# A graph network on one core: scatters by source in groups of four columns instead of seven, dealt out anew over six stages

### Which function is being tuned?

```python
edge_index = jnp.stack([src, dst])
x = _layernorm(x + _L0_gnn_ref(x, edge_index, edge_attr_4, ...))   # attention, sums by dst, batch norm
x = _layernorm(x + _L1_gnn_ref(x, edge_index, edge_weight, ...))   # two graph convolutions, sums by dst
x = _layernorm(x + _L2_gnn_ref(x, edge_index, edge_weight, ...))   # own part and neighbours' part, sums by dst
x = _layernorm(x + _L3_gnn_ref(x, edge_index, edge_weight, ...))   # sums by src

def _L3_gnn_ref(input, edge_index, edge_vals, weight, bias):
    support = jnp.matmul(input, weight)
    dst, src = (edge_index[0], edge_index[1])
    messages = support[src] * edge_vals[:, None]
    output = jax.ops.segment_sum(messages, dst, num_segments=input.shape[0])
    return output + bias
```

### What does the change do?

A group holds four columns (`SC_EACH`), not seven, and the shares are given in groups of four. In columns the shares were 28, 28, 70, 14, 140 and 112, and are now 32, 32, 64, 8, 128 and 128; in groups they were 4, 4, 10, 2, 20 and 16, and are now 8, 8, 16, 2, 32 and 32. The total is 392 columns both times, in 56 groups before and 98 after. The staging buffers shrink with the group.

```diff
@@ -61,7 +61,7 @@
 ACCW = F + 12
 DEN, DEG, ABOVE = F, F + HEADS, F + HEADS + 1
 ATT = 2 * HEADS + 1
-SC_EACH = 7
+SC_EACH = 4
 TINY = 1e-30
@@ -2068,7 +2068,7 @@
         rec = held.sb("rec", [P, TILES_PAD, REC_SRC])
         acc = held.sb("acc", [P, NT + 1, ACCW])
 
-        shares = (4, 4, 10, 2, 20, 16)
+        shares = (8, 8, 16, 2, 32, 32)
         assert sum(shares) * SC_EACH == EC
```

### What did one profiled run look like?

The page is one execution under the profiler, slowest core; times in us unless marked ns, Lnnn a source line. Parts: engine busy times, 40 slices in busy tenths (PEclk is TensorE's granted clock), DMA queues, the critical chain, the costliest instruction groups (busy, mean ns, idle before and its releaser), DMA issues. The chain is left out here.

```text
span 4136.7 us, 68983 instructions
## 1 busy us (share of the span) xinstructions
PE 2919.2 (71%) x12429; PEld 1618.0 (39%) x12430; DVE 2573.6 (62%) x4950; ACT 1769.8 (43%) x3868; POOL 2873.9 (69%) x2928
## 2 busy tenths in 40 slices
PE   7688811588888667666557766866788891887878
PEld 6455500356666244444334444332222240222224
DVE  9799915667777674444544445656667761666665
ACT  1122200466666553444334444324555550555554
POOL 7777777477666467777777777776777765777760
PEclk8899955799999885667756677988999995999999
DMA  3222101566666163333343333326777711677763
GB/s 112 85 91 91 58 9 33 174 176 176 172 172 172 37 151 101 102 103 104 103 134 104 104 104 102 75 55 174 205 203 204 203 60 50 192 204 201 207 182 115
DMA packets 211011, 527.37 MB, mean 127 GB/s; under 512 B 63735, under 2 KB 71039, under 8 KB 210493
## 3 DMA queue, kind: packets, MB, share of 16 engines
q0 software_dynamic: 157600, 413.73, 35.5%
q1 hardware_dynamic: 53314, 112.45, 8.9%
HBM read 482.49 MB, written 43.49 MB: 127 GB/s over the span
## 5 line engine op out<-in xcount | busy, mean ns | idle before, releaser
L1545 PE MATMUL g_part<-g_rows,g_hot 128*128 x3328 | 1506.6, 591 | 612.6 <-SPq L1459 524.0
L1527 DVE TENSOR_TENSOR k_acc<-k_acc,g_part 128x256 f32 (+1 forms) x1664 | 921.5, 554 | 728.8 <-PE g_part L1545 595.3
L1545 PEld LDWEIGHTS g_part<-g_rows,g_hot 128*128 128x128 f32 x3328 | 705.2, 232 | 1413.8 <-issue 1351.0
L1480 ACT ACTIVATE g_rows<-g_rows,k_rec 128x256 f32<-128x256 f32 (+1 forms) x1176 | 680.7, 579 | 829.2 <-DMA g_rows<-x_scaled_w,g_index 277.0
L1496 POOL DMA_INDIRECT g_rows<-x,g_index x784 | 763.7, 974 | 279.0 <-issue 170.2
L1159 POOL DMA_INDIRECT at_rows<-h_table,at_index x392 | 412.7, 1053 | 215.8 <-issue 110.8
L1184 ACT ACTIVATE at_rows<-at_rows,gat_att 128x128 f32<-128x128 f32 x1176 | 386.5, 391 | 213.4 <-PE at_part L1214 175.2
L1496 POOL DMA_INDIRECT g_rows<-x_scaled_w,g_index x392 | 379.8, 969 | 130.6 <-issue 94.4
L1496 POOL DMA_INDIRECT g_rows<-hidden_scaled,g_index x392 | 378.1, 964 | 125.3 <-issue 85.2
L631 POOL DMA_INDIRECT edges_by_dst<-fr_records,f_dst_slots x392 | 376.7, 961 | 119.5 <-issue 116.8
L1210 PE MATMUL at_part<-at_rows,at_hot 128*128 x832 | 356.1, 510 | 108.1 <-SPq L1148 85.2
(11 more groups left out here) (400 smaller groups left out, 3540.2 us busy)
## 6 DMA issues: line engine op xcount, KB each, us to landing
f_rows<-low_rows SPq DMA_DIRECT2D x28, 896.0 KB
x<-n_out SPq DMA_DIRECT2D x75, 256.0 KB, 4.6
n_x<-x SPq DMA_DIRECT2D x50, 256.0 KB, 3.9
g_rows<-x,g_index POOLq DMA_INDIRECT x784
f_x_in<-in_x SPq DMA_DIRECT2D x25, 256.0 KB, 2.8
h_table<-f_h SPq DMA_DIRECT2D x25, 256.0 KB
gat_h_all<-h_table SPq DMA_DIRECT2D x5, 1280.0 KB, 18.6
n_x<-in_x SPq DMA_DIRECT2D x25, 256.0 KB
```

The lines of the kernel that those rows point to most:

```text
L1480: act.activation(rows[:, n, :], rows[:, n, :], ACT.Copy, scale=col(rec[:, :, R_W], g * BT + (h * BT + n))).then_inc(weighed, 1)
L1527: dve.tensor_tensor(here, here, part[u % RING][:, 0:width].unsqueeze(1), ALU.add).then_inc(added, 1)
L1545: pe.matmul(part[u % RING][:, 0:width], hot[:, u % (2 * HOTS), :], rows[:, bass.ds(place[n], 1), :].rearrange("p o f -> p (o f)"), start=T ...
```

### What were the times without the change?

| what | value |
|---|---|
| time, median of 3 runs (lowest to highest) | 4137.86 us (4134.91 to 4144.41) |
| time of the profiled execution | 4138.52 us |
| its span | 4136.7 us |
| TensorE busy | 2919.2 us (71%) |
| GpSimd (POOL) busy | 2873.9 us (69%) |
| VectorE (DVE) busy | 2573.6 us (62%) |
| ScalarE (ACT) busy | 1769.8 us (43%) |
| scatters by source under the node passes (L212) | 336 DMAs, 338.4 us busy, 129.0 us idle before them |
| scatters by source under the other two stages (L212) | 28 DMAs each |

### Did it help?

Change in run time: +0.26%.

The changed kernel takes 4150.26 us (median of 12 runs, 4144.99 to 4157.71), the kernel before 4140.57 us in the same runs (4134.91 to 4144.81): ratio 1.0026, 95% interval 1.0017 to 1.0035. It is slower by 10 us. The direction was forecast; of the 25 us that were forecast 15 are not there.

A forecast was written before the change was run, and what follows sets the result against it. GpSimd's stream of scatters was taken to bound the two long node passes, gcn_output and sage_output. The terms 34 - 6 - 3 = +25 us gave 4163 us, between 4154 and 4172 us.

The forecast's parts named there:

- That GpSimd's stream ends both long passes: In gcn_output and sage_output, GpSimd goes on scattering to 2793 and 3477 us while TensorE, VectorE and ScalarE stand idle.
- The stream of `sage_output`: In sage_output, 32 groups of four at 6.07 us take 194 us against 160: +34 us.
- What follows the stream: Between a stage's last scatter and the next stage: the prediction gave no term for any change here.
- The stream of `gcn_output`: In gcn_output, 32 groups of four at 6.17 us take 197 us against 203: -6 us.
- The two short shares: gat_output and gcn_hidden, ending close to their passes' own work: -3 us for the two together, an estimate.
- That the larger shares of the attention weights and the batch norm stay hidden: 4 columns and 4 groups more each, some 9 us, taken to be hidden under their VectorE and TensorE work.
- The way to the other side: A smaller group's copies and wait overlap its neighbours' issue, so its own cost isn't paid: about -3 us, 4135 us.

### Why the prediction missed: the sum left out GpSimd's DRAIN

**The forecast in short.** It was +25 us, 4163 us: +34 us for the stream of scatters in `sage_output`, -6 us for the one in `gcn_output`, -3 us for the two short shares (`gat_output` and `gcn_hidden`), nothing for all else. In the traces these terms are +35.15, -8.96 and -6.2 us; what follows the two long streams, which the forecast had at nothing, is -9.65 us, and all else -1.1 us. That makes +9.2 us, and the kernel took 9.7 us more. Of the 15.8 us between the forecast and the traces, 9.65 lie in what follows the streams.

**What made the kernel slower.** The stream of scatters bounds `sage_output`, and it grew from 159.85 to 195.0 us, with 16 columns and 16 groups more. The regrouping is what costs: with groups of seven kept and 126 columns under each of the third and fourth pass, the kernel took 4132.21 us, 9.9 us less than before (ratio 0.9976, 0.9966 to 0.9986); the changed kernel, with 128 columns under each and groups of four, takes 9.7 us more (ratio 1.0026). Both have a short DRAIN behind the streams (the instruction with which GpSimd closes a stage, more below), so it does not tell them apart. Between the two lie 28 more groups in the two passes at 0.83 us each, 23 us, and 4 more columns at 1.27 us, 5 us. In the traces the two streams of the changed kernel are 23.2 us longer together (194.2 and 195.0 us against 185.5 and 180.5), so some 5 us of that sum are missing; most of them are long single issues in the `gcn_output` stream of the kernel with groups of seven. The shorter shares of the first two passes give some 6 us back. The 0.83 us was isolated: 112 columns took 159.85 us in 16 groups and 169.85 us in 28.

**That GpSimd's stream ends both long passes: right.** TensorE, VectorE and ScalarE are idle in the stretches at 2770 and 3430 us in both traces, and each stage's end follows the last scatter.

**The stream of `sage_output`, forecast +34 us: right,** 35.15 us measured. A quiet group of four takes 5.88 us, from 1.27 us a column and 0.82 us a group. The forecast did not know the pause ahead of the 114th scatter, 1.9 us that the old share of 112 did not have; without it the growth would have been 33.3 us, so the closeness to 1 us is in part luck.

**What follows the stream, not in the sum at all: the step that failed.** The sum took the time between a stage's last scatter and the next stage as fixed, without giving a reason. It fell from 11.83 to 4.12 us in `sage_output` and from 6.72 to 4.78 us in `gcn_output`, 9.7 us together, of which the closing DRAIN of GpSimd, for which every engine waits, accounts for 7.8 and 1.0 us; in `gcn_output` the other 1.0 us lies ahead of the DRAIN, where GpSimd waits for the last scatter to land. In the streams of scatters by source that DRAIN takes 0.083 us for each scatter since the last DRAIN, up to 112 scatters (9.19 us); a longer stream pauses ahead of the 114th scatter, and the DRAIN then pays only for what exceeds 112 (1.35 us for 128, 2.33 us for 140). The pause costs about 1.9 us (2.19 us of idleness where 0.30 us is usual), the DRAIN 9.19 us for 112. The old share of `sage_output`, 112 columns, had the longest closing DRAIN of all shares of scatters by source. That it is the pause which takes the 112 off the count is inferred from the two standing together in all six such streams; in the first stage, with 417 scatters in a row, no pause is seen and the DRAIN takes 7.32 us. Three kernels bear the count out: with groups of seven and 126 columns under each long pass the DRAIN took 1.19 us; the changed kernel with 144 and 112 columns in place of 128 and 128 had the 9.19 us back behind the 112 and took 16.7 us more than the kernel before (ratio 1.0038, 1.0024 to 1.0051); and a further DRAIN put in the middle of both streams of the changed kernel raised the last one to 5.28 us and the time to 28 us over the kernel before (ratio 1.0064, 1.0050 to 1.0077). The difference could have been read from the trace of the kernel before: 11.83 us of idleness after 112 scatters, 6.72 us after 140.

The Trainium skill, "Perfetto Trace Analysis", Per-engine timelines, has DRAIN as an instruction of the sequencer alone, whose recorded time is its execution. This case's trace has the record but not a small or fixed one: on GpSimd behind the scatters by source it goes from 0.70 to 9.19 us with the number of scatters issued before it. The Trainium skill, "DMA: Bandwidth & Descriptors", SWDGE vs HWDGE vs iDMA, says that GpSimd's own cores write each DMA's descriptors into rings in SBUF. That would fit a count that has to be settled after some number of scatters, but no run here looks into the rings, and what the DRAIN settles stays open.

**The stream of `gcn_output`, forecast -6 us: too small,** -8.96 us measured. One part of it was the pause ahead of the 114th scatter, 3.34 us of idleness in the old stream and 2.10 us in the new one, which the sum had spread over the columns as stray long issues. The rest is such long issues, fewer of them in the new trace; why is open.

**The two short shares, forecast -3 us as an estimate: too small,** -6.2 us. `gcn_hidden` went from 26.50 to 22.44 us with 8 columns instead of 14, so its stream did set its end. In `gat_output` the forecast gain of the shorter stream did not come: the last scatter ended 0.6 us later than before, the DRAIN was 0.5 us shorter (5.27 us instead of 5.76 us), and the closing barrier fell at the same time within 0.1 us. The next stage's first gather still came 2.15 us earlier, all of it behind the barrier, where packets of code had been loaded before and none were now. So the sign of that half of the term came right by luck.

**That the larger shares of the attention weights and the batch norm stay hidden: right,** and with much more than the 9 us that were forecast. The first of these streams went from 50.3 to 70.8 us, the second from 40.3 to 57.8 us; yet the stage after the attention weights began only 1.05 us later, and `gat_output` at 1438.1 us in both.

**The way to the other side** (a group's own cost hidden under its neighbours, which would have left the kernel 3 us faster) did not happen: 0.83 us a group is paid in full.

### What carries over to other kernels?

Where GpSimd issues many small indirect DMAs, read not only the stream but what stands between its last issue and the next stage, by the DRAIN's own record: here, behind the scatters by source, 126 cost 1.2 us there and 112 cost 9.2 us. Read it for each stream, since the 417 scatters of the first stage did not follow the same count. When work is dealt out over stages in which one engine ends last, each batch's fixed cost (0.83 us here for two copies and a wait) is paid once per batch on the path, so larger batches are worth more than a finer division. A sum of issue times alone gave +25 us where the kernel was 10 us slower.

### What did the runs show of the hardware that was not expected?

- GpSimd's DRAIN took 0.082 to 0.087 us for each scatter since the last one, in all that closed a stream of scatters by source in the kernel before, the changed one and the two with other shares alone, four kernels with six streams each (8 scatters 0.70 us, 14 1.18, 28 2.33, 32 2.67, 64 5.27, 70 5.76, 112 9.19), and started from zero again after 112: 126 scatters 1.19 us, 128 1.35, 140 2.33, 144 2.66.
- All six streams of scatters by source that were longer than that, in these four kernels, paused once, ahead of their 114th scatter, for 2.10 to 3.34 us of idleness, in groups of four and of seven alike; with a DRAIN in the middle they did not. The 417 scatters of the first stage had no such pause in the kernel before or the changed one (longest idle stretch 0.31 us), and the DRAIN behind them took 7.32 us. Why they differ is open.
- Before, two 8 KB packets of code were loaded while GpSimd stood between its barrier and the first gather after `gat_output`, and so they were in the other kernel with groups of seven; in the three kernels with groups of four there were none in that stretch, and in the changed kernel the gather came 2.15 us earlier after the same barrier. The DMA queues of the kernel before, from 1541 to 1552 us:

```profile
q1 hardware_dynamic: 144, 0.13, 4.2%
q14 instruction: 2, 0.02, 1.0%
q0 software_dynamic: 32, 0.00, 0.3%
```

  That the load caused the delay, and for which engine the code was, is not shown; it is read from the traces alone and was not tried by itself.
